# Placing the transposed probabilities of a windowed attention with SBUF-to-SBUF transfers

## The diff under test

The four transposed heads in PSUM bank 6 are evacuated by one ScalarE activation into a new tile `pc`. Nine transfers on SyncE's queue then copy blocks of 32 or 64 rows, 512 bytes each row, from `pc` to their places in a new tile `pT` (a slab of 128 columns for each window, and one more for the window that straddles the halves; its other places are cleared once). `pc` and `pT` have two buffers each, and the value matmul waits for the transfers (`moved0`, `moved1`). To make room, the raw qkv weights are no longer loaded a layer at a time: `w_raw` holds two pieces of an eighth, and SyncE loads the next piece when one has been split into high and low parts. The loops that use `w_raw` are written in pairs, so that the slot is a constant.

```diff
+SLABS = 2 * NW + 1
+LANDED = 16 * SLABS
...
-        w_raw = sb("w_raw", [P, 2 * QKV])
+        w_raw = sb("w_raw", [P, 2 * PIECE])
         wh = sb("wh", [P, 2, 3, INNER], F32R)
         wl = sb("wl", [P, 2, 3, INNER], F32R)
         xh = sb("xh", [P, N], F32R)
         xl = sb("xl", [P, N], F32R)
+        pc = sb("pc", [P, 2, NW, HG * WIN])
+        pT = sb("pT", [P, 2, SLABS, HG * WIN])
...
-        pT0 = part(HG * (P + WIN)).rearrange("p (h n) -> p h n", h=HG)
-        pT1 = part(HG * P).rearrange("p (h n) -> p h n", h=HG)
...
+        def moves_done(i, g, back):
+
+            return LANDED * (2 * i + (g - back) // 2 + 1)
+
...
-            sp.dma_start(w_raw[:, 0:QKV], A["L0_ffn_Wqkv"][0]).then_inc(S["ld_raw"], 16)
+            def load_piece(l, b, slot):
+                sp.dma_start(w_raw[:, slot * PIECE:(slot + 1) * PIECE],
+                             A["L0_ffn_Wqkv"][l][:, bass.ds(b * PIECE, PIECE)]).then_inc(S[f"ld_raw{slot}"], 16)
+
+            for b in range(2):
+                load_piece(0, b, b)
...
-            sp.wait_ge(S["ld_raw"], 16)
-            sp.dma_start(w_raw[:, QKV:2 * QKV], A["L0_ffn_Wqkv"][1]).then_inc(S["ld_raw"], 16)
-            for l in range(1, DEPTH):
-
-
-                c = (l + 1) % 2 * QKV
-                sp.wait_ge(S["ld_raw"], 16 * (l + 1))
-                sp.wait_ge(S["split_lo"], B * l)
-                sp.dma_start(w_raw[:, c:c + QKV], A["L0_ffn_Wqkv"][(l + 1) % DEPTH]).then_inc(S["ld_raw"], 16)
-
-                sp.wait_ge(S["f_y"], B * l)
-                load_wo(l)
-                sp.wait_ge(S["f_hg"], 3 * B * l)
-                load_w1(l)
-                sp.wait_ge(S["f_y2"], B * l)
-                load_w2(l)
+            for p in range(2, B + 2):
+                sp.wait_ge(S["split_lo"], p - 1)
+                load_piece(p // B, p % B, p % 2)
+
+            def place(i, g):
+
+                k = (g - 3) % 2
+                sp.wait_ge(S["pc_set"], done(i, g, 3))
+                wait(sp, "o_mm", done(i, g, 5))
+                moves = [(WIN, WIN, 0, 0, 0), (2 * WIN, WIN, 0, NW, P - WIN), (3 * WIN, WIN, 0, NW + 1, 0)]
+                moves += [(t * 2 * WIN, 2 * WIN, w, t * (NW + 1) + w, (w - 1) * WIN) for t in range(TT) for w in range(1, NW)]
+                for r, n, w, slab, d0 in moves:
+                    sp.dma_start(pT[d0:d0 + n, k, slab, :], pc[r:r + n, k, w, :]).then_inc(S[f"moved{k}"], 16)
+
+            def iteration(i, l, slot):
+                for g in range(NG):
+                    if live(unit(i, g, 3)[0]):
+                        place(i, g)
+                if l is not None:
+                    sp.wait_ge(S["split_lo"], B + i + 1)
+                    load_piece(l, (i + 2) & (B - 1), slot)
+
+            for l in range(DEPTH):
+                i0, near, far = l * B, (l + 1) % DEPTH, l + 2 if l + 2 <= DEPTH else None
+                for i in range(i0, i0 + B):
+                    iteration(i, near if i < i0 + 6 else far and far % DEPTH, i % 2)
+                    if l and i == i0:
+                        sp.wait_ge(S["f_y"], i0)
+                        load_wo(l)
+                    if l and i == i0 + 1:
+                        sp.wait_ge(S["f_hg"], 3 * i0)
+                        load_w1(l)
+                    if l and i == i0 + 2:
+                        sp.wait_ge(S["f_y2"], i0)
+                        load_w2(l)
+            iteration(ITERS, None, 0)
...
-                        pool.tensor_tensor(wl_flat[:, bass.ds(c0, PIECE)], w_raw[:, bass.ds(c0, PIECE)],
+                        pool.tensor_tensor(wl_flat[:, bass.ds(c0, PIECE)], w_raw[:, parity * PIECE:(parity + 1) * PIECE],
                                            wh_flat[:, bass.ds(c0, PIECE)].bitcast(F32), ALU.subtract).then_inc(S["split_lo"], 1)
 
-            sweep(pool, body)
+            sweep_pairs(pool, body)
...
-                        act.wait_ge(S["ld_raw"], 16)
-                        act.activation(wh_flat[:, bass.ds(b * PIECE, PIECE)], w_raw[:, bass.ds(b * PIECE, PIECE)], ACT.Copy).then_inc(S["split_hi"], 1)
-
-            g_body(0)
-            g_body(1)
-            with act.Fori(2, B - 1) as b:
-                g_body(b)
-            g_body(B - 1, more=False)
-            g_body(B)
+                        act.wait_ge(S[f"ld_raw{slot}"], 16 * ((b >> 1) + 1))
+                        act.activation(wh_flat[:, bass.ds(b * PIECE, PIECE)], w_raw[:, slot * PIECE:(slot + 1) * PIECE], ACT.Copy).then_inc(S["split_hi"], 1)
+
+            g_body(0, 0)
+            g_body(1, 1)
+            with act.Fori(2, B - 2, 2) as b:
+                g_body(b, 0)
+                g_body(b + 1, 1)
+            g_body(B - 2, 0)
+            g_body(B - 1, 1, more=False)
+            g_body(B, 0)
...
-                        wait(act, "o_mm", done(i, g, 4))
-                        src = PS[:, 6, :].rearrange("p (h n) -> p h n", h=HG)
-                        for t in range(TT):
-                            dst = (pT0, pT1)[t]
-                            for w in range(NW):
-                                k0, s0, q0 = (w - 1) * WIN, t * 2 * WIN, w * WIN
-
-                                if w == 0:
-                                    moves = [(s0 + WIN, WIN, dst, 0, 0)] + [(s0, WIN, pT0, P - WIN, P)] * t
-                                elif k0 % (2 * WIN) == 0:
-                                    moves = [(s0, 2 * WIN, dst, k0, q0)]
-                                else:
-                                    moves = [(s0, WIN, dst, k0, q0), (s0 + WIN, WIN, dst, k0 + WIN, q0)]
-                                for r, n, to, d0, c0 in moves:
-                                    last = act.activation(to[d0:d0 + n, :, c0:c0 + WIN], src[r:r + n, :, q0:q0 + WIN], ACT.Copy)
-                        last.then_inc(S["pT_set"], 1)
+                        k = gj % 2
+                        wait(act, f"moved{k}", moves_done(i, g, 5))
+                        act.activation(pc[:, k].rearrange("p w (h n) -> p h w n", h=HG),
+                                       PS[:, 6, :].rearrange("p (h w n) -> p h w n", h=HG, w=NW), ACT.Copy).then_inc(S["pc_set"], 1)
...
-                        pe.wait_ge(S["pT_set"], done(i, g, 4))
+                        k = gj % 2
+                        pe.wait_ge(S[f"moved{k}"], moves_done(i, g, 4))
                         if live(i):
                             pe.wait_ge(S["v_set"], done(i, g))
                         wait(pe, "o_set", done(i, g, 5))
                         for a in range(PR):
-                            for t, q0, probs in ((0, 0, pT0), (1, P, pT1)):
+                            for t, q0, slabs in ((0, 0, slice(0, NW + 1)), (1, P, slice(NW + 1, SLABS))):
                                 for e in range(2):
                                     h = 2 * a + e
-                                    n = probs.shape[2]
+                                    n = (slabs.stop - slabs.start) * WIN
                                     last = pe.matmul(PS[e * DH:(e + 1) * DH, 2, a * N + q0:a * N + q0 + n],
-                                                     v[:, 1 - parity, gj, t, h * DH:(h + 1) * DH], probs[:, h, :],
+                                                     v[:, 1 - parity, gj, t, h * DH:(h + 1) * DH], pT[:, k, slabs, h * WIN:(h + 1) * WIN],
...
-                        wait(pe, "pT_set", done(i, g, 4))
+                        wait(pe, "pc_set", done(i, g, 4))
```

More of the change, by code:

```diff
@@ L173, in bass_dual_attention @@
         wl_flat = wl[:, :, :, :].rearrange("p u a n -> p (u a n)")
-        names = """ld_x_first ld_x_rest ld_const ld_gw ld_tables ld_vec ld_raw ld_wo ld_w1 ld_w2 st_out
+        names = """ld_x_first ld_x_rest ld_const ld_gw ld_tables ld_vec ld_raw0 ld_raw1 ld_wo ld_w1 ld_w2 st_out
         vec_clear zeroed cleared ones_set mask_set temp_set spread_mm qscale_set voidk_set ln_step ln_guess g_bias ln_sq xn_t state_set rot_set
@@ L180, in bass_dual_attention @@
         split_hi split_lo xh_set xl_set s_qk s_v sq_set v_set ss_set ssm_set ssl_set guess_set nw1_set nw2_set nw3_set rn_set t1_set t2_set add_set qn_set
-        tq_mm tk_mm qT_set kz_set s_mm mx_set sub_set exp_set sum_set inv_set pn_set pt_mm pT_set o_mm o_set
+        tq_mm tk_mm qT_set kz_set s_mm mx_set sub_set exp_set sum_set inv_set pn_set pt_mm pc_set moved0 moved1 o_mm o_set
         f_y f_x1 f_xs2 f_mean f_xc f_sq f_var f_ve f_ln f_guess f_n1 f_n2 f_rs f_xr f_xn f_vec f_hg f_hgc f_gate f_h f_y2
@@ L237, in glive @@
             return not isinstance(b, int) or 0 <= b < B
[L239 to L244, removed]
         def state(rows, b, shift):
@@ L395, in _, with body @@
             pool.memset(kz[:, :, :, :, :], 0.0)
-            pool.memset(pT0[:, :, :], 0.0)
-            pool.memset(pT1[:, :, :], 0.0).then_inc(S["cleared"], 1)
-            def body(i):
+            pool.memset(pT[:, :, :, :], 0.0).then_inc(S["cleared"], 1)
+            def body(i, parity):
                 for g in range(NG):
@@ L479, in _, with g_body @@
                     take_keys(0)
```

(19 more changed lines are left out.)

## The computation

```python
# x: (8, 256, 128). First a layer norm, one full attention (16 heads of 8, one void key); in parallel
# with it, from the same xn, the stack of six layers that this document is about:
DIM, DEPTH, HEADS, DIM_HEAD, WINDOW = 128, 6, 16, 64, 32
for i in range(DEPTH):
    x = attn_layer(shift_tokens(x), Wqkv[i], q_scale[i], k_scale[i], Wo[i]) + x
    x = ffn_layer(shift_tokens(x), ln_g[i], ln_b[i], W1[i], b1[i], W2[i], b2[i]) + x

def attn_layer(x, Wqkv, qs, ksc, Wo):
    q, k, v = split_heads(x @ Wqkv)          # 16 heads of 64
    q, k = l2norm(q) * qs, l2norm(k) * ksc   # then rotary tables
    q, k = rotate(q), rotate(k)
    return local_attention(q, k, v) @ Wo

def local_attention(q, k, v):
    # 8 windows of 32 queries; each sees its own 32 keys and the 32 before them
    sim = jnp.einsum('bhwie,bhwje->bhwij', bq, bk2) * 8.0
    sim = jnp.where(mask, -big, sim)
    attn = softmax(sim, -1)
    return jnp.einsum('bhwij,bhwje->bhwie', attn, bv2)
```

## Baseline

| | before |
|---|---|
| median of 3 runs | 2424.12 us (2404.72 to 2429.45) |
| profiled execution | span 2426.1 us |
| busy, share of the span | PE 80%, PEld 64%, DVE 82%, ACT 80%, POOL 62% |
| busy, 500 to 1000 us | PE 79%, DVE 87%, ACT 86%, POOL 69% |
| granted TensorE clock, 500 to 1000 us | 0.98 |
| mean traffic | 9 GB/s |
| split subtract L449, once in each of the 48 iterations | first at 366.9 us, last at 2352.9 us: 42.3 us per iteration |
| eleven copies L624, whole kernel | 2112 copies, 572.9 us busy, mean 271 ns |

### Its profile

How to read it: one execution, slowest core, us unless ns; L and a number is a source line. 1 busy time by engine, 2 the same in 40 slices (tenths; PEclk the granted TensorE clock), 3 DMA queues, 4 the chain that set the end, 5 groups by cost and what they waited for, 6 DMA issues and landing times. The chain is left out here.

```text
span 2426.1 us, 57423 instructions
## 1 busy us (share of the span) xinstructions
PE 1931.5 (80%) x17906; PEld 1552.2 (64%) x18098; DVE 1981.1 (82%) x3256; ACT 1944.5 (80%) x4913; POOL 1497.8 (62%) x1917
## 2 busy tenths in 40 slices
PE   4999987887778787778878777787887778787786
PEld 3777766666666666666666666666666666666664
DVE  4777767888888898888889888888988888888883
ACT  2666658888888888888888888888888888888884
POOL 3232247776767676676767667666766766666671
PEclk9999989999999999999999999999999999999997
DMA  4000000000001000000000010000000000000000
GB/s 117 1 1 0 0 27 1 1 2 1 1 9 35 1 0 1 1 15 29 1 1 0 9 35 1 0 1 1 11 33 1 1 0 1 15 3 1 1 0 18
DMA packets 29158, 22.64 MB, mean 9 GB/s; under 512 B 14276, under 2 KB 27090, under 8 KB 28114
## 3 DMA queue, kind: packets, MB, share of 16 engines
q1 hardware_dynamic: 29010, 21.21, 2.9%
HBM read 20.16 MB, written 1.05 MB: 9 GB/s over the span
## 5 line engine op out<-in xcount | busy, mean ns | idle before, releaser
L624 ACT ACTIVATE arena<-PS 32x128 f32<-32x128 f32 (+1 forms) x2112 | 572.9, 271 | 213.3 <-PE PS L1076 189.4
L407 POOL TENSOR_TENSOR arena<-arena,rinv 128x512 f32<-128x512 f32 x192 | 200.1, 1042 | 482.2 <-DVE rinv L827 482.2
L437 POOL TENSOR_TENSOR arena<-arena 128x1024 f32<-128x1024 f32 x192 | 472.3, 2460 | 3.3 <-DVE arena L834 3.3
L1041 PE MATMUL PS<-arena 128*64 128x160 f32 (+1 forms) x3072 | 240.5, 301 | 262.7 <-ACT arena L549 243.5
L432 POOL TENSOR_TENSOR arena<-arena,rn 128x512 f32<-128x512 f32 x384 | 412.6, 1095 | 25.4
L819 DVE TENSOR_TENSOR arena<-PS,rot 128x512 f32<-128x512 f32 x384 | 247.1, 685 | 197.2 <-ACT arena L546 195.3
L1041 PEld LDWEIGHTS PS<-arena 128*64 128x64 f32 x3072 | 190.9, 140 | 309.0 <-ACT arena L549 285.0
L1067 PE MATMUL PS<-arena 128*32 128x128 f32 x6144 | 229.3, 295 | 106.3 <-issue 98.1
L546 ACT ACTIVATE arena<-PS 128x512 f32<-128x512 f32 x384 | 209.4, 596 | 45.3 <-issue 28.2
L834 DVE TENSOR_TENSOR arena<-PS,rot 128x512 f32<-128x512 f32 x384 | 239.8, 666 | 1.0 <-POOL arena L437 1.0
L849 DVE TENSOR_REDUCE ss<-arena 128x16 f32<-128x1024 f32 x192 | 232.1, 1209 | 0.0
(11 more groups left out here) (146 smaller groups left out, 4895.1 us busy)
## 6 DMA issues: line engine op xcount, KB each, us to landing
w_raw<-in_L_ffn_Wqkv SPq DMA_DIRECT2D x7, 1536.0 KB, 6.5
wo<-in_L_ffn_Wo SPq DMA_DIRECT2D x6, 512.0 KB, 3.8
w<-in_L_ffn_W SPq DMA_DIRECT2D x6, 341.0 KB, 2.9
result<-x_tok SPq DMA_DIRECT2D x4, 256.0 KB, 2.5
x_tok<-in_L_attn_x SPq DMA_DIRECT2D x1, 896.0 KB, 5.7
w<-in_L_ffn_W SPq DMA_DIRECT2D x6, 128.0 KB
arena<-in_c_rot SPq DMA_DIRECT2D x1, 256.0 KB, 10.5
arena<-in_c_mask SPq DMA_DIRECT2D x1, 256.0 KB, 12.3
```

The lines of the kernel that those rows point to most:

```text
L437: pool.tensor_tensor(t1[:, k, :], t1[:, k, :], t2, ALU.add).then_inc(S["add_set"], 1)
L624: last = act.activation(to[d0:d0 + n, :, c0:c0 + WIN], src[r:r + n, :, q0:q0 + WIN], ACT.Copy)
L1041: last = pe.matmul(PS[e * DH:(e + 1) * DH, 2, a * N + q0:a * N + q0 + n], v[:, 1 - parity, gj, t, h * DH:(h + 1) * DH], probs[:, h, :], st ...
```

## On the chip

New time over old: 1.2611, so slower.

| | before | after |
|---|---|---|
| median | 2422.59 us (4 runs, 2404.72 to 2429.45) | 3051.58 us (4 runs, 3046.21 to 3057.58) |
| ratio | | 1.2611, 95% interval 1.2565 to 1.2657 |
| profiled span | 2426.1 us | 3053.9 us |
| one iteration, from the first to the last of the 48 split subtracts | 42.3 us | (2955.9 - 367.5) / 47 = 55.1 us |

The change makes the kernel 26% slower. The page of the changed kernel: span, busy time of each engine, the granted TensorE clock in 40 slices, the chain that ended last, three groups (busy, mean ns, idle before and its releaser) and two DMA issues. L1062, the value matmuls, is L1041 of the kernel before.

A forecast was written before the change was run, and what follows sets the result against it. The prediction took a ring of waits, once per head group, as the bound: three groups of 10.7 us and one of 13.9 make 46.0 us an iteration, 3.7 more, times 48 about +175 us; 2590 us, range 2460 to 2710.

The forecast's parts named there:

- the interval between issues: Nine transfers in SyncE's queue: 0.47 us per issue, so the last is issued 3.8 us after the first.
- The ring, not an engine's load: Main loop: a ring of waits once per head group bounds it; no engine is full, VectorE and ScalarE about 86%.
- The hop: From the transposes' end to the value matmuls: 0.7 + 3.8 + 2.5 = 7.0 us, against 5.2 us before.
- The landing: End of a group's nine transfers: the last lands 2.5 us after its issue.
- TensorE's own stretch: From the start of the value matmuls to the transposes' end: 3.7 us, against 4.1 us before.
- The fourth group: Group 3, copies behind two table loads and the Gelu: 7.8 - 0.8 + 0.6 + 6.3, giving 13.9 us.
- The sum: One iteration: 3 x 10.7 + 13.9 = 46.0 us, 3.7 us more than before.
- The prediction's last step: Whole kernel: 3.7 us more an iteration, times 48, about +175 us, predicted as 2590 us.
- way to faster: Issues every 0.35 us, last landing in 2.0 us: about 2330 us; faster by over 1% had chance 0.14.
- The weights in eighths cost little: Loading of the qkv weights: small transfers issued well ahead that cost little; no size given.

## Review

### Why the forecast direction held and its size did not

The main cause: the nine SBUF-to-SBUF transfers of a head group are issued one after another on one queue, 0.63 us apart, and stand in the ring that sets the pace (value matmuls, scores, transposes, copy, transfers, next value matmuls). From the end of the transposes to the next value matmuls, called the hop here, it takes 7.9 us instead of 4.8 to 5.2 us. Over an iteration the four hops (the fourth counted from its copy's start) are 11.4 us longer, of some 13 us by which the iteration grew. With the same bytes in five transfers the kernel took 2483 us instead of 3052 us, with the nine shared between two queues 2496 us, with only one of the nine 2185 us; with nine transfers of half the bytes it still took 3016 us.

Two steps of the prediction failed: the interval between issues was taken too short, and TensorE's own work was priced at the full clock. Averages below are over the iterations of one trace.

- **The ring, not an engine's load, bounds the kernel: right.** ScalarE fell from 1945 to 1527 us of busy time and the kernel became 629 us slower. With a single transfer, the other blocks left out, the iteration fell from 42.3 to 37.3 us.
- **The hop, forecast at 7.0 us: the mechanism right, one term too small.** It was 7.86 us in a typical turn. The interval of the issues was taken as 0.47 us from two loads at the kernel's start, and was 0.63 us here (0.60 us of issue and a gap): eight intervals are 5.04 us and not 3.8, so 1.26 us more. The landing was 2.07 us with the matmul's release, and not 2.5, so 0.43 us less. Net 0.86 us for this group and, on average, 3.5 us of an iteration. The two loads that it was read from were large and plain; a lone placement here took 0.46 us too, but placements back to back take 0.60.
- **TensorE's own stretch, from the value matmuls to the transposes' end, forecast at 3.7 us: the step that failed outright.** It took durations from a kernel whose clock stood at 0.98 and kept them while it gave TensorE a longer wait in every group. The stretches of the first three groups came to 5.5, 5.1 and 5.8 us on average, at granted clocks of 0.65, 0.58 and 0.71: part of the matmuls ran at 1.2 GHz instead of 2.4. With twelve matmuls whose results are not used put into the wait, the clock rose from 0.85 to 0.97 over the kernel, the stretches fell to 3.8, 3.7 and 4.1 us, and the time fell from 3052 to 2852 us, although TensorE did more work. The Trainium skill (TensorE: Matmul & The Clock Gate, What's actually happening) says that a gate sets the clock by how busy the array has been recently; this pair of runs agrees. The length of one wait does not tell the clock by itself: stretches behind waits of 2.6, 4.5 and 3.6 us had clocks of 0.68, 0.64 and 1.00.
- **The trace of the kernel before had a sign of it.** In the first group of an iteration, behind the longest hop, the stretch of before had an average clock of only 0.82. These are its value matmuls after one such hop (start us, busy us, idle before in brackets); in the three groups before it they took 1.20 us:

```profile
1258.14 1.97 PE L1041 MATMUL PS<-arena 128*64 128x160 f32 x16 [3.33 <-ACT arena L549]
```

- **The fourth group, forecast at 13.9 us: 15.3 us on average.** Its copy stands behind the Gelu and began 7.5 us after the value matmuls, forecast 7.0; with the wait filled it began 7.1 us after them. From the copy's start to the next value matmuls it took 7.8 us, forecast 6.9, for the intervals named above.
- **The sum.** Forecast 46.0 us an iteration, measured 55.1. Of the 9.1 us between them the hops are 3.5, the three stretches 5.2 and the fourth copy's later start 0.5, which is the whole within 0.1 us. The filled wait took 5.2 us an iteration from the stretches and the copy's start, so nearly all of their 5.7 us is the clock's. It gained only 4.3 us net, because its hops were 1.0 us an iteration longer. The prediction's last step also rounds: 46.0 us gives 2599 us and not 2590, and its way to faster 2314 us and not 2330.
- **"The weights in eighths cost little": wrong sign.** With this part alone the kernel took 2367 us against 2418 us (ratio 0.9776, 2.2% less), and a ScalarE standstill of about 1.4 us in every second iteration was gone. It hid 50 us of what the placements cost, which is 684 us.
- **The way to faster, issues every 0.35 us: not seen.** No placement was issued in less than 0.46 us on SyncE's queue or 0.56 us on ScalarE's. Some weight loads on SyncE's queue took 0.33 us to issue.

Two rules of the Trainium skill bear on the cause. DMA: Bandwidth & Descriptors (Issuing engines are not separate DMA queues) says that issuing from several engines saves only the sequencer's time to initiate a transfer, and that this is usually small relative to the transfer. The first half agrees: the second queue took four intervals, 2.5 us, from the hop. The second half does not fit here: one issue was 0.60 us against a landing of 1.8 us, eight intervals were 5.0 us, and the second queue saved 555 us. Perfetto Trace Analysis (DMA Optimizations) advises to spread transfers over engines where the issuing engine is busy with slices and the DMA engines are not; the trace has that picture (the queue without a pause for nine issues, the DMA engines 13% busy), and the run agrees.

### What to carry to other kernels

On this path a set of small transfers cost its count times the issue interval plus one landing, and half the bytes changed it by about 1%; count the issues before the bytes, and compare with the copies they replace (eleven ScalarE copies took 3.1 us here, nine issues 5.0 us and 2.1 us of landing). Before a forecast lengthens TensorE's wait in every turn of a ring, price the matmuls behind the wait at the lower clock too, and look in the trace for a group that already has such a wait. And when a change has two halves, time each alone: here a gain of 2.2% stood inside a loss of 26%.

### What the runs showed of the hardware that was not expected

- An issue of a placement takes 0.46 us alone and 0.60 us right behind another; 256-byte and 512-byte rows, and two-dimensional pieces three times as large, take the same 0.60 us. Landing was 1.9 us at the median for 64 rows of 512 bytes, 1.8 us for 32 rows, and 2.1 us for pieces three times as large.
- ScalarE's queue issues beside SyncE's without slowing it: 0.63 and 0.59 us at the median.
- Matmuls whose results are thrown away made the kernel 200 us faster, because those behind them then ran at 2.4 GHz.
- ScalarE lost about 1.4 us in every second iteration of the kernel before, 20 times between 500 and 2200 us, each time just behind a packet of an instruction queue. With the weights in eighths the standstills were gone, and nearly all such packets with them (101 before, 4 after). The code loading goes with the standstill; which part of the edit removed it stays open.
- With the twelve matmuls added to TensorE's code an instruction queue moved 3.56 MB instead of 0.43, and 80 issues on SyncE's queue took over 0.8 us, each within 0.2 us of a packet of an instruction queue. No run separates the two.
